# Twelve expert slots inside the last state-space steps, eight result buffers, slot loops written out

## The diff under test

Slots 1 to 12 are executed inside steps 65 to 70, two in each, with their own instruction sequences; the slot groups afterwards begin at slot 13. Table part 0 is made in steps 60 to 63, its eight running sums by one multiplication and one reduction. In the early slots ScalarE copies both expert weights and uses Tanh with the factor 1/2 moved to the gate, and VectorE multiplies twice. The rows of batch 5 are scattered in steps 59 to 63 (pattern LATE in place of SPREAD). Result buffers are eight instead of four, and the two loops over slot groups are unrolled. Some buffers move so that slots and steps don't share them.

```diff
@@ buffers
+        GXT = [XT[:, 2 * HP3 + P * a:2 * HP3 + P * a + P] for a in range(2)]
+        WS = [a[:, 0:2 * HID].rearrange("p (w h) -> p w h", w=2) for a in (PR[:], X[:].rearrange("p t c -> p (t c)"))]
+        RESULTS = 2 * GROUP
+        YE = sb("YE", [P, RESULTS, C])
+        EARLY = 12
+        FIRST = EARLY // GROUP
+        def early_slots(base, i):
+            return (2 * i - 1, 2 * i) if base == TILES and 1 <= i <= EARLY // 2 else ()
@@ slot_groups
-            for g in range(LEAD):
-                group(g * GROUP)
-                between(g)
-            with eng.Fori(LEAD * GROUP, (TURN - 1) * GROUP + 1, GROUP) as t:
-                group(t)
-            for g in range(TURN, GROUPS):
+            for g in range(FIRST, GROUPS):
                 group(g * GROUP)
                 between(g)
@@ TensorE
+            def early_x(n):
+                j = (n - 1) % GROUP
+                pe.wait_ge(s(f"gx{j}_loaded"), 16 * ((n - 1) // GROUP + 1))
+                if n > 1:
+                    pe.wait_ge(s("h1_used"), n - 1)
+                nc.tensor.transpose(pX[:, HP3:HP3 + P], GX[:, j, 0:C], ident[:]).then_inc(s("gxt_ps"), 1)
+            def early_hidden(n):
+                par = (n - 1) % 2
+                pe.wait_ge(s("gxt_ready"), n)
+                pe.wait_ge(s("w1_ready"), n)
+                for m, (h0, hn) in enumerate(HC):
+                    last = mm(pX[0:hn, P * m:P * m + P], WS[par][:, 0, h0:h0 + hn], GXT[par], start=True, stop=True, skip_group_check=True)
+                last.then_inc(s("h1_ps"), 1)
+                pe.wait_ge(s("w3_ready"), n)
+                if n > 1:
+                    pe.wait_ge(s("ye_ready"), n - 1)
+                for m, (h0, hn) in enumerate(HC):
+                    last = mm(pX[0:hn, 512 + P * m:512 + P * m + P], WS[par][:, 1, h0:h0 + hn], GXT[par], start=True, stop=True, skip_group_check=True)
+                last.then_inc(s("h3_ps"), 1)
+            def early_result(n, expert):
+                par = (n - 1) % 2
+                pe.wait_ge(s("hh_ready"), n)
+                for m, (h0, hn) in enumerate(HC):
+                    last = mm(pX[:, 512 + HP3:512 + HP3 + C], HT[par][0:hn, m, :], W2[0:hn, bass.ds(expert, 1), m, :], start=m == 0, stop=m == len(HC) - 1, skip_group_check=True)
+                last.then_inc(s("y_ps"), 1)
...
@@ in TensorE's step, after the diagonal product; after the decays; after the projections; at its end
+                if early:
+                    if i > 1:
+                        early_result(early[0] - 1, expert(early[0] - 1))
+                    early_x(early[0])
...
+                if early:
+                    early_hidden(early[0])
...
+                if early:
+                    early_x(early[1])
+                    early_result(early[0], expert(early[0]))
...
+                if early:
+                    early_hidden(early[1])
@@ VectorE's step
-                if base == TILES and i == 1:
+                if base == TILES - NT and i == 4:
                     table_counts(0)
+                if base == TILES - NT and i == 5:
                     table_firsts(0)
-                if base == TILES and i == 2:
                     table_slots(0)
-                if base == TILES and i == 3:
+                if base == TILES - NT and i == 6:
                     table_tiles(0)
-                if base == TILES and i == 4:
+                if base == TILES - NT and i == 7:
                     table_experts(0)
                     table_digits(0)
+                if early:
+                    early_gated(early[1])
```

More of the change, by code:

```diff
@@ L133, in conv_attn_ssm_moe @@
         itile = sb("itile", [P, SLOTS])
-        GE = [a[:, 0:n * E].rearrange("p (t e) -> p t e", e=E) for a, n in zip((PR[:], SX[:].rearrange("p a m t -> p (a m t)")), COUNT)]
+        GE = [a[:, 0:n * E].rearrange("p (t e) -> p t e", e=E) for a, n in zip((XT[:], SX[:].rearrange("p a m t -> p (a m t)")), COUNT)]
+        upto8, NT8 = sb("upto8", [P, E, E]), sb("NT8", [P, E, E])
         TB = sb("TB", [P, 3, SLOTS])
@@ L142, in conv_attn_ssm_moe @@
         GX = sb("GX", [P, GROUP, ROW])
-        GXT = TA[:, 0:2, :]
         HP3 = P * len(HC)
         SH = XT[:, 0:2 * HP3].rearrange("p (a h) -> p a h", a=2)
[L147 to L151, removed]
+        GXT = [XT[:, 2 * HP3 + P * a:2 * HP3 + P * a + P] for a in range(2)]
+        WS = [a[:, 0:2 * HID].rearrange("p (w h) -> p w h", w=2) for a in (PR[:], X[:].rearrange("p t c -> p (t c)"))]
+        HT = [V[:].rearrange("p t c -> p (t c)")[:, HP3 * a:HP3 * a + HP3].rearrange("p (k t) -> p k t", t=P) for a in range(2)]
+        RESULTS = 2 * GROUP
+        YE = sb("YE", [P, RESULTS, C])
+        DIX = sb("DIX", [P, RESULTS, 1], mybir.dt.uint32)
+        GATE = sb("GATE", [P, RESULTS, 1])
         xg = nc.dram_tensor("rows_by_expert", [ROWS, ROW], fp32, kind="Internal").ap()
@@ L225, in batches, with early_group @@
                 step(i // NT * NT, i % NT)
[L227 to L230, removed]
+        EARLY = 12
+        FIRST = EARLY // GROUP
+        PIECES = {FIRST + 1: (TILES, 7), FIRST + 2: (TILES + NT, 0), FIRST + 3: (TILES + NT, 1), FIRST + 4: (TILES + NT, 2), FIRST + 5: (TILES + NT, 3)}
+        LATE_ROWS = {FIRST + 6 + n: (2 * n, 2 * n + 1) for n in range(NT)}
+        TABLE = {EARLY + 29 + 2 * n: n for n in range(6)}
+        LEAD, TURN = FIRST + 14, FIRST_SLOT[1] // GROUP - 1
+        def early_slots(base, i):
+            return (2 * i - 1, 2 * i) if base == TILES and 1 <= i <= EARLY // 2 else ()
+        def early_group(i):
+            return (2 * i - 2) // GROUP * GROUP
         GROUPS = SLOTS // GROUP
@@ L318, in fetch @@
                 row = sp.value_load(TBI[0:1, 0, bass.ds(t + j, 1)], min_val=0, max_val=ROWS - P)
-                if not (isinstance(t, int) and t == 0):
+                if not (t == 0):
                     sp.wait_ge(s("gxt_ps"), t + j + 1 - GROUP)
@@ L328, in results_written @@
             def results_written(slots):
-                for j in range(GROUP):
-                    sp.wait_ge(s(f"ye{j}_scattered"), 16 // GROUP * slots)
+                for j in range(RESULTS):
+                    sp.wait_ge(s(f"ye{j}_scattered"), 16 // RESULTS * slots)
             def y_load(b, h):
@@ L342, in _ @@
             fetches(0)
-            with sp.Fori(GROUP, (LEAD + 2) * GROUP + 1, GROUP) as t:
-                fetches(t)
+            for g in range(1, LEAD + 3):
+                fetches(g * GROUP)
             for g in range(LEAD + 3, LEAD + 7):
@@ L349, in _ @@
                         fill_up(1, [2 * (g - LEAD - 3) + j // 2])
-            with sp.Fori((LEAD + 7) * GROUP, TURN * GROUP + 1, GROUP) as t:
-                fetches(t)
+            for g in range(LEAD + 7, TURN + 1):
+                fetches(g * GROUP)
             rows_complete(1)
@@ L391, in step @@
                 tk = slice(P * half, P * half + P)
+                early = early_slots(base, i)
+                if early:
+                    t = early_group(i)
+                    if i == 1:
+                        pe.wait_ge(s("experts_loaded"), 16 * 5)
+                        pe.wait_ge(s("table_ready"), 1)
+                    if t not in early_experts:
+                        early_experts[t] = experts_of(pe, t)
+                    expert = lambda n: early_experts[t][n - t]
                 if there(base, o):
@@ L581, in hidden @@
                 pe.wait_ge(s("w1_ready"), n)
+                if n == EARLY + 2:
+                    pe.wait_ge(s("ye_ready"), EARLY)
                 for k, (h0, hn) in enumerate(HC):
-                    last = mm(pX[0:hn, 512 * par + P * k:512 * par + P * k + P], WS[:, par, 0, h0:h0 + hn], GXT[:, par, :], start=True, stop=True, skip_group_check=True)
+                    last = mm(pX[0:hn, 512 * par + P * k:512 * par + P * k + P], WS[par][:, 0, h0:h0 + hn], GXT[par], start=True, stop=True, skip_group_check=True)
                 last.then_inc(s("h1_ps"), 1)
@@ L587, in hidden @@
                 for k, (h0, hn) in enumerate(HC):
-                    last = mm(pY[0:hn, 512 * par + P * k:512 * par + P * k + P], WS[:, par, 1, h0:h0 + hn], GXT[:, par, :], start=True, stop=True, skip_group_check=True)
+                    last = mm(pY[0:hn, 512 * par + P * k:512 * par + P * k + P], WS[par][:, 1, h0:h0 + hn], GXT[par], start=True, stop=True, skip_group_check=True)
                 last.then_inc(s("h3_ps"), 1)
@@ L592, in result @@
                 pe.wait_ge(s("hh_ready"), n)
-                if not isinstance(n, int) or n > 2:
+                if n > EARLY + 2:
                     pe.wait_ge(s("ye_ready"), n - 2)
@@ L599, in result @@
                 for k, (h0, hn) in enumerate(HC):
-                    last = mm((pd, pb)[par][:, 0:C], HT[0:hn, par, k, :], W2[0:hn, bass.ds(expert, 1), k, :], start=k == 0, stop=k == len(HC) - 1)
+                    last = mm((pd, pb)[par][:, 0:C], HT[par][0:hn, k, :], W2[0:hn, bass.ds(expert, 1), k, :], start=k == 0, stop=k == len(HC) - 1)
```

(103 more changed lines are left out.)

38 lines of the change are left out of this document (26 added, 12 removed).

## The program it belongs to

```python
q, v = inputs * dw1 @ pw1 + b1, inputs * dw2 @ pw2 + b2
out = softmax(q @ q.T) @ v * gamma + inputs
...
z, xBC, dt = split(rmsnorm(x) @ W_in.T)
xs, B, C = silu(causal_conv(xBC)); dt = softplus(dt + dt_bias)
state = state * exp(-dt * exp(A_log)) + dt * xs * B;  y = state @ C + Dp * xs
out = x + (rmsnorm(y * silu(z)) * gnorm_w) @ W_out.T
...
probs = softmax(flat @ router_w.T); topk_probs, topk_idx = top_k(probs, 2)
gates = topk_probs / (sum(topk_probs) + 1e-09)
h = silu(flat @ w1.T) * (flat @ w3.T);  y = h @ w2.T      # for each chosen expert, hidden width 341
out = sum(gates * y)
```

## Where the time went without the edit

| what | value |
|---|---|
| time, median of 3 executions (lowest, highest) | 1212.71 us (1211.24, 1214.21) |
| profiled execution: span, first to last instruction | 1181.1 us |
| mean granted TensorE clock, share of full speed | 0.970 |
| TensorE (PE) busy | 1083.7 us, 92% |
| VectorE (DVE) busy | 852.1 us, 72% |
| ScalarE (ACT) busy | 754.7 us, 64% |
| GpSimd (POOL) busy | 624.9 us, 53% |
| first slot's fetch issued; first slot's transpose on TensorE | 827.1 us; 839.6 us |
| last slot's transpose on TensorE | 1157.0 us |

### One profiled run, no edit

How to read it: one execution, slowest core, us unless ns; L and a number is a source line. 1 busy time by engine, 2 the same in 40 slices (tenths; PEclk the granted TensorE clock), 3 DMA queues, 4 the chain that set the end, 5 groups by cost and what they waited for, 6 DMA issues and landing times.

```text
span 1181.1 us, 29643 instructions
## 1 busy us (share of the span) xinstructions
PE 1083.7 (92%) x8432; PEld 998.3 (85%) x8433; DVE 852.1 (72%) x3071; ACT 754.7 (64%) x1903; POOL 624.9 (53%) x981
## 2 busy tenths in 40 slices
PE   3889999999999999999999999867889999999993
PEld 2779888888988988988888888856789999999883
DVE  3488888988988888888898898776355644444564
ACT  1567777777767777767777777742476666666551
POOL 8122444467557566556646655743744665444442
PEclk9999999999999999999999999976799999999997
DMA  7200000001000100100100000010122222223666
GB/s 221 61 1 28 10 2 28 6 24 39 11 25 11 38 19 18 39 20 10 46 6 24 22 13 15 10 28 10 49 60 62 80 78 74 73 64 92 173 181 183
DMA packets 76439, 57.73 MB, mean 49 GB/s; under 512 B 10725, under 2 KB 70669, under 8 KB 76301
## 3 DMA queue, kind: packets, MB, share of 16 engines
q1 hardware_dynamic: 58285, 33.75, 10.5%
q0 software_dynamic: 8704, 17.97, 4.5%
q10 hardware_dynamic: 9312, 4.33, 1.3%
HBM read 32.27 MB, written 24.81 MB: 48 GB/s over the span
## 4 chain that ended last, share of the span: by engine, by line
PE 60%; DVE 11%; POOL 10%; issue 10%; ACT 3%; DMA 2%; SPq 2%; DVEq 1%; POOLq 0%; ACTq 0%
PE pc L433 7%; PE pY L588 7%; PE pX L583 6%; PE pa L483 5%; PE pb L600 3%; PE pd L600 3%; PE pY L399 3%; DVE CV L1232 2%; PE pc L437 2%; POOL rows_by_expert L991 2%; PE pX L412 2%; PE pa L444 2%; PE pX L414 2%; PE pX L413 2%; DMA GX<-rows_by_expert 2%
## 5 line engine op out<-in xcount | busy, mean ns | idle before, releaser
L1003 POOL DMA_INDIRECT results_by_choice<-YE,DIX x144 | 143.2, 995 | 147.6 <-ACT YE L786 132.5
L991 POOL DMA_INDIRECT rows_by_expert<-XA,SL x128 | 147.6, 1153 | 35.2 <-issue 35.2
L1481 DVE TENSOR_TENSOR V<-XT,pY 128x384 f32<-128x384 f32 x144 | 79.7, 554 | 116.1 <-ACT XT L777 111.5
L433 PEld LDWEIGHTS pc<-XDT,M 128*128 128x128 f32 x1024 | 128.3, 198 | 14.0 <-issue 9.5
L433 PE MATMUL pc<-XDT,M 128*128 128x64 f32 x1024 | 126.6, 279 | 6.4 <-DVE CT L1238 6.4
L1232 DVE SCALAR_TENSOR_TENSOR CV<-XBC,cw,CV 128x256 f32<-128x256 f32 x288 | 132.0, 513 | 0.0
L483 PE MATMUL pa<-V,PT 128*128 128x128 f32 x1024 | 127.3, 278 | 0.2 <-issue 0.2
L934 POOL TENSOR_TENSOR YG<-Y,SZ 128x256 f32<-128x256 f32 x64 | 46.5, 726 | 149.5 <-DVE Y L1266 135.7
L583 PE MATMUL pX<-TA,XBC 128*128 128x128 f32 (+1 forms) x864 | 121.2, 277 | 2.3 <-ACT TA L769 1.9
L588 PE MATMUL pY<-TA,XBC 128*128 128x128 f32 (+1 forms) x864 | 121.2, 277 | 1.2 <-DVE XBC L1485 1.0
L483 PEld LDWEIGHTS pa<-V,PT 128*128 128x128 f32 x1024 | 119.3, 192 | 2.7 <-issue 0.7
(11 more groups left out here) (283 smaller groups left out, 2891.6 us busy)
## 6 DMA issues: line engine op xcount, KB each, us to landing
GX<-rows_by_expert SPq DMA_DIRECT2D x144, 65.0 KB, 1.8
XT<-in_xT_dram SPq DMA_DIRECT2D x8, 512.0 KB, 4.0
X<-in_x_dram SPq DMA_DIRECT2D x16, 256.0 KB, 3.0
out_dram<-T ACTq DMA_DIRECT2D x16, 256.0 KB
results_by_choice<-YE,DIX POOLq DMA_INDIRECT x144
rows_by_expert<-XA,SL POOLq DMA_INDIRECT x128, 2.4
XA<-results_by_choice SPq DMA_DIRECT2D x8, 256.0 KB, 5.1
W<-in_w1T_dram SPq DMA_DIRECT2D x1, 1364.0 KB
```

The costliest lines, as they stand in the source:

```text
L433: mm(pc[:, 64 * h:64 * h + 64], M[:, h, :], XDT[:, e % 2, HD * h:HD * h + 64], start=h == 0, stop=False, skip_group_check=True)
L991: g.indirect_dma_start(xg, bass.IndirectOffsetOnAxis(ap=SL[:, j // NT, j % NT:j % NT + 1], axis=0), XA[:, j // NT, j % NT, :], None).then_ ...
L1003: g.indirect_dma_start(yg, bass.IndirectOffsetOnAxis(ap=DIX[:, j, :], axis=0), YE[:, j, :], None).then_inc(s(f"ye{j}_scattered"), 16)
L1481: tt(HT[:, par].rearrange("p k t -> p (k t)"), SH[:, par, :], pY[:, 512 * par:512 * par + HP3], ALU.mult).then_inc(s("hh_ready"), 1)
```

## Expected

Bounds: TensorE in attention steps and slots, the chain between engines in the last state-space steps. Sum: 25 + 8 + 3 - 15 - 4 = 17 us saved, giving 1195.5 us, range 1183 to 1211.

## Timing with the edit

New time over old: 0.9961, so close to no change.

The kernel after takes 1208.12 us (median of 13; 1201.67 to 1211.6) where the kernel before takes 1210.83 us (median of 13; 1208.6 to 1214.21): ratio 0.9961, 95% interval 0.9948 to 0.9973. By the ratio it is 0.4% faster, some 4.7 us of 1210.83 us (the two medians by themselves lie 2.7 us apart), and 17 us were forecast.

The account below looks back on a forecast made before the run.

Parts of the forecast that it names:

- Twelve slots fewer in the loop save 25 us: Slots at the kernel's end: twelve fewer, at 2.1 us each with TensorE busy throughout, save 25 us there.
- buffers and a warm start 3 more: Slots at the kernel's end: result buffers and a warm start of the slots give perhaps 3 us.
- Two slots bring 4.2 us of TensorE to a step: Six steps from 768.74 to 839.56 us: two slots add some 4.2 us of TensorE per step, fitting beside its work.
- their chain makes a step 2 to 3 us longer: Same six steps: the slot's serial operations through one PSUM tile lengthen each by 2 to 3 us, 15 us in all.
- strongest way to the slower side: Six steps: slot chain adds itself whole, 7 us each, 42 us in all, about 1223 us; chance of slower 0.12.
- A fuller TensorE may keep the clock up: Six steps, granted clock 0.80 and 0.84: more TensorE work might keep the clock up; no size of its own.
- The table's removal gives the last steps 8 us back: Last state-space steps: four table parts of about 1 us, ahead of a 3.11 us TensorE wait, give back 8 us.
- Table and scatters cost the attention steps 4 us: Attention steps: the table and earlier scatters cost an estimated 4 us, since VectorE has a little room.

## Looking back

### Why the prediction was right about the direction and wrong about the size

The forecast was 1195.5 us, 17 us saved; the measured ratio is 0.9961, about 4.7 us. The range, 1183 to 1211 us, held the time. **Main cause: the early slots made the stretch from step 65 to the first slot of the loop 27 us longer where 15 were forecast, because their work on TensorE was nearly all added to it (30.5 us more busy time, 3.5 us less idle time); and the table, moved into the attention steps, cost 11 us there where 4 were forecast.** Without early slots, all else as in the change, that stretch took 59.9 us, with them 86.8.

The sizes below are from traces of one execution each, set against a second trace of the kernel before, whose execution (1212.98 us) is like the timed ones; the first trace, from which the forecast was made, is not. Point by point, as the sum was put:

- *Twelve slots fewer in the loop save 25 us, buffers and a warm start 3 more.* Too low. A slot was priced at 2.1 us from a stretch in which TensorE never stood; the timed executions have stops, and the second trace of the kernel before spent 352.0 us on 144 slots where the first spent 317.4 us between the same transposes. The loop became 34 us shorter. The price came from an execution that the times did not repeat; that its span was 30 us under every time then known was to be seen beforehand. As for the extras: loops written out and eight buffers showed no gain (all of the change but the early slots: ratio 1.0051; the table and the scatters moved alone: 1.0037). This miss, 6 us to the good, hid part of the others: that the time lies in the range is in part luck.
- *Two slots bring 4.2 us of TensorE to a step, which "fits beside its work"; only their chain makes a step 2 to 3 us longer, 15 in all.* The overlap is the step that failed: 27 us. Without early slots the profile shows TensorE busy for 42.9 us of the stretch and idle for 17.0, with them busy for 73.4 and idle for 13.4. Twelve slots are 25 us of TensorE even at the loop's 2.1 us each, more than the 17 us that stood idle once the table had left. One of the two stretches from which the forecast read TensorE's idle share held the table's wait of 3.11 us, which the sum then gave back once more with the table. And the idle time was not filled: TensorE's waits for the steps' own operations in the stretch fell from some 17 to 4 us, but 9 us of waits for the slots' own copies and multiplications came in (3.9 of them in one stop beside scatters), as a slot hands over between three engines through one PSUM tile. The last slot, with little beside it, takes 4.7 us. So of the strongest way to the slower side (the slot chain adds itself whole, 42 us) the adding came true, but what was added is mostly TensorE's own work and not the waits of the chain. With the result scatters of these slots moved into the loop the stretch took 77.7 us: 18 of the 27 us stayed. The other 9 us, 6.7 of them TensorE's time for the same matmuls at a lower granted clock (0.86 instead of 0.96), came with the scatters, which had no term in the sum; in the loop they cost more still (342.4 us instead of 317.8, ratio 1.0062 for the kernel). With eight early slots, none in the last two steps, the stretch took 75.1 us, but the ratio, 0.9971, can't be told from that with twelve.
- *A fuller TensorE may keep the clock up.* Not in the whole of that stretch: the granted clock was 0.86 there in the kernel after and 0.85 without early slots (0.96 with early slots but their scatters moved away). In the kernel after it was 1.00 from 830 to 854 us, but 0.79 from 854 to 870 us, a mean between its two levels (1.00 is 2.4 GHz, 0.50 is 1.2 GHz), after ScalarE and VectorE had stood in step 70 for up to 5.7 us and TensorE for 3.9 us.
- *The table's removal gives the last steps 8 us back.* Right: 9 us (69.3 to 60.5 with the table and the scatters moved alone).
- *Table and scatters cost the attention steps 4 us, since VectorE has a little room.* Wrong: 11 us; 10 of them came with the table by itself, since with the scatters left in their old places the stretch from step 58 to step 65 still took 89.5 us instead of 79.4. VectorE's idle share is spread between its waits, and table work placed at a step's end stood right ahead of what TensorE waited for (2.34 us in one step). The move did not gain the 4 us that were forecast: with the late scatters the ratio was 1.0037 (1.0014 to 1.0060), with the old ones 0.9995 (0.9972 to 1.0018).

The account of the two traces closes at -1.3 us, and one term of it is open: +3.4 us at the start, where the change does almost nothing. They lie wholly ahead of the first scan step (its diagonal product starts at 82.1 us instead of 78.6), and two kernels that run the same instructions up to there, the table moved with the scatters and without them, had 82.0 and 79.8 us, so part of it is not the change's. The times have 4.7 us for the whole; the trace after is from the slowest of its executions. How much the early slots win by themselves is open too: 11 us by the ratios (0.9961 over 1.0051), 4.5 us by the two traces (31.4 us less in the loop, 27 us more ahead of it).

### What to carry to other kernels

Before pricing anything from a trace, set its span against the times: a trace some 28 us shorter than every timed execution prices the stretch without the stops that the times contain. Before work is moved into gaps, sum up the idle time of the busiest engine that is left there when the other parts of the change are done, and count no wait twice: here 17 us were idle and the work was at least 25 us. Where that work has only one buffer, count its hand-overs between engines as well, as they open gaps of their own (9 us here). And an engine's idle share is no room for a serial piece if the piece stands in program order ahead of what the bounding engine waits for.

### What the runs showed of the hardware

Runs of GpSimd's indirect scatters, one about 0.3 us after the other, go with stops of the other engines. One such stop of the kernel after, from its timeline:

```profile
944.56 1.07 POOL L1119 DMA_INDIRECT rows_by_expert<-XA,SL  x1 [0.30 <-issue]
...
945.50 0.27 PE L634 MATMUL pa<-ident,GX 128*128 128x128 f32 x1
...
945.94 0.96 POOL L1119 DMA_INDIRECT rows_by_expert<-XA,SL  x1 [0.30 <-issue]
...
947.20 0.96 POOL L1008 DMA_INDIRECT results_by_choice<-YE,DIX  x1 [0.30 <-issue]
949.03 0.28 ACT L885 ACTIVATE XT<-pa 128x128 f32<-128x128 f32 x1 [4.04 <-remote]
...
949.36 0.94 PE L643 MATMUL pX<-XT,PR 128*128 128x128 f32 x6 [2.26 <-ACT XT L885]
```

The transpose that ScalarE waits for is shown as done at 945.77 us, ScalarE reads it 3.3 us later, 0.9 us after the last scatter of the run has ended. Each of the nine runs of four or five scatters in the slots of the kernel after goes with a stop of ScalarE of 2.6 to 4.0 us. Ten stops of ScalarE cost 34.2 us of waiting in the slots after, ten 38.7 us in the second trace of the kernel before, none in its first. With the result scatters of the twelve early slots moved among slots 69 to 92 there were sixteen, 61.0 us, the new ones where the scatters now stood: that scatters moved there bring stops there was shown. That close scatters are enough was not: the first trace has runs of six, 0.3 us apart, and in one of them (947.84 to 955.12 us) TensorE was busy for all of the 7.28 us. What holds the engines, and why the first trace is free of it, stays open.

Two notes on reading these rows. Of TensorE the Trainium skill says (Perfetto Trace Analysis, "Summary: the profiler window per engine type") that its shown end is an estimate and the true one is hidden; this trace fits that, with 945.77 us shown and ScalarE starting at 949.03 us, so TensorE itself may have been what stood; it is not shown. Of a scatter the same page says ("DMA Instruction — SWDGE (GPSIMD)") that the interval shown ends with the writing of descriptors and not with the data; the first trace agrees: 1153 ns on GpSimd for the rows' scatter, 2.4 us from issue to landing.
